# Token positions found one chunk earlier, nine more scatters inside attention, and a third of the first dense stage's low parts on GpSimd

### What does this kernel compute?

```python
x = x + attention(layernorm(x), ctx, ctx, mask)      # 32 x 128 tokens, width 128, 16 heads of 8
h = layernorm(x)                                     # 4096 tokens
rw = route(h)                                        # 64 experts, 8 of them per token, weights sum to 2.5
routed = einsum('eth,te->th', mlp_e(h), rw)          # each expert: 128 -> 88 -> 128, silu(gate) * up
out = x + routed + mlp_shared(h)                     # the shared expert: 128 -> 176 -> 128
```

### What does the change do?

Counting the experts and finding the ends of their slots moves from turns 1 and 3 of chunk 6 to turns 6 and 7 of chunk 5; positions and offsets move from turns 4 to 6 of chunk 6 to its turns 0 to 2. Nine of the 128 scatters are issued in chunk 6, beside the 28 in chunk 7, which leaves 91 instead of 100 for the first dense stage. There GpSimd takes the low part of each dense item with j % 3 == 2, which are 19 of the 60; VectorE had them all. In the last dense stage GpSimd has every second low part, as before.

```diff
-EARLY = (3, 3, 3, 4, 4, 4, 4, 3)
+EARLY = (0, 0, 0, 2, 2, 1, 2, 2, 3, 3, 3, 4, 4, 4, 4, 3)
...
         def by_pool(n):
             m, j = dense_at(n)
-            return n >= N_LAST and m is not None and j % 2 == 1
+            return m is not None and (n >= N_LAST and j % 2 == 1 or n < PLACE["group", 0] and j % 3 == 2)
...
-                    if not nxt:
-                        for e in range(sum(EARLY[:u]), sum(EARLY[:u + 1])):
+                    if isinstance(c, int) and c >= NC - 2:
+                        turn = NU * (c - NC + 2) + u
+                        for e in range(sum(EARLY[:turn]), sum(EARLY[:turn + 1])):
                             scatter(e // TK, e % TK)
...
+                    if isinstance(c, int) and c == NC - 3:
+                        if u == 6:
+                            count_tiles()
+                        if u == 7:
+                            find_ends()
                     if isinstance(c, int) and c == NC - 2:
+                        if u in (0, 1):
+                            make_keys(u)
                         if u == 1:
-                            count_tiles()
-                        if u == 3:
-                            find_ends()
-                        if u in (4, 5):
-                            make_keys(u - 4)
-                        if u == 5:
                             find_places()
-                        if u == 6:
+                        if u == 2:
                             keep_offsets()
```

More of the change, by code:

```diff
@@ L317, in before @@
                 kind = "last"
-                count = len(USES["head"]) + len(USES["first"]) + (NC - 3) * len(USES["second"]) + len(USES["inner"])
+                count = (len(USES["head"]) + len(USES["first"]) + (NC - 4) * len(USES["second"]) + len(USES["count"])
+                         + len(USES["inner"]))
             else:
-                kind = "inner" if isinstance(c, int) and c == NC - 2 else "second"
+                kind = {NC - 3: "count", NC - 2: "inner"}.get(c, "second") if isinstance(c, int) else "second"
                 count = len(USES["head"]) + len(USES["first"]) + (c - 1) * len(USES["second"])
+                if kind == "inner":
+                    count += len(USES["count"]) - len(USES["second"])
             return count + USES[kind].index(use)
@@ L837, in chunk @@
                     copy_rows(c, u)
-                    if isinstance(c, int) and c == NC - 2:
-                        if u == 1:
-                            copy_sums("count", n_sb[:, :], slice(0, NE), slice(0, 2), s_cn, 1)
-                        if u == 3:
-                            copy_sums("ends", end_sb[:, :], slice(0, NE), slice(0, 1), s_en, 1)
-                        if u in (4, 5):
-                            h = u - 4
-                            copy_sums("places", key[:, h * ST // 2:(h + 1) * ST // 2, :].rearrange("p i e -> p (i e)"),
-                                      slice(0, 128), slice(0, 512), s_po, h + 1)
-                        if u == 6:
+                    if isinstance(c, int) and c == NC - 3:
+                        if u == 6:
+                            copy_sums("count", n_sb[:, :], slice(0, NE), slice(0, 2), s_cn, 1)
+                        if u == 7:
+                            copy_sums("ends", end_sb[:, :], slice(0, NE), slice(0, 1), s_en, 1)
+                    if isinstance(c, int) and c == NC - 2:
+                        if u in (0, 1):
+                            copy_sums("places", key[:, u * ST // 2:(u + 1) * ST // 2, :].rearrange("p i e -> p (i e)"),
+                                      slice(0, 128), slice(0, 512), s_po, u + 1)
+                        if u == 2:
                             copy_sums("offsets", off_f, slice(0, 1), slice(0, NT), s_of, 1)
@@ L1114, in count_tiles @@
             def count_tiles():
-                dve.wait_ge(s_b6, after(NC - 2, "count"))
+                dve.wait_ge(s_b6, after(NC - 3, "count"))
                 dve.wait_ge(s_lists, 48)
@@ L1124, in find_ends @@
             def find_ends():
-                dve.wait_ge(s_b6, after(NC - 2, "ends"))
+                dve.wait_ge(s_b6, after(NC - 3, "ends"))
                 v.tensor_scalar(passed[:, :], tile_no, end_sb[:, 0:1], None, ALU.is_ge).then_inc(s_c2, 1)
@@ L1609, in chunk @@
                         attend(c - 1, CB - 1)
-                    if isinstance(c, int) and c == NC - 2:
[L1612 to L1618, removed]
+                    if isinstance(c, int) and c == NC - 3:
+                        if u == 6:
+                            count_experts(at("count"))
+                        if u == 7:
+                            find_ends(at("ends"))
+                    if isinstance(c, int) and c == NC - 2:
+                        if u in (0, 1):
+                            find_places(u, at(f"places{u}"))
+                        if u == 2:
                             find_offsets(at("offsets"))
```

### Where does the old version spend its time?

One profiled execution on the slowest core, in us unless ns is written; L12 is line 12 of the kernel. 1 busy time (PEld: TensorE's weight loads), 2 busy tenths in 40 slices (PEclk: granted clock), 3 DMA queues, 4 the chain that ended last, 5 costly groups with the idle time before them and its releaser, 6 DMA issues. The chain is left out here.

```text
span 909.4 us, 23353 instructions
## 1 busy us (share of the span) xinstructions
PE 817.5 (90%) x8125; PEld 520.7 (57%) x8125; DVE 737.5 (81%) x1497; ACT 538.9 (59%) x1022; POOL 504.6 (55%) x609
## 2 busy tenths in 40 slices
PE   4988898989888889879999999998999999999996
PEld 2555555555564555435555989998754544444443
DVE  1457876867777877899999899876889999989997
ACT  3556555555655446445565666666666666676664
POOL 6146656474663675777775000000288888888762
PEclk9999998989999989999999999999999999999999
DMA  5036546171720316711113999999511121111110
GB/s 156 21 98 176 140 121 193 46 214 38 205 59 26 143 50 89 117 48 48 50 48 80 188 224 244 221 236 218 139 36 39 38 62 39 48 40 50 48 31 24
DMA packets 160854, 93.01 MB, mean 102 GB/s; under 512 B 86454, under 2 KB 155254, under 8 KB 160502
## 3 DMA queue, kind: packets, MB, share of 16 engines
q1 hardware_dynamic: 152566, 74.95, 34.6%
q0 software_dynamic: 8192, 16.79, 6.7%
HBM read 28.01 MB, written 46.92 MB: 82 GB/s over the span
## 5 line engine op out<-in xcount | busy, mean ns | idle before, releaser
L904 ACT ACTIVATE v_z<-ps 128x512 f32<-128x512 f32 (+1 forms) x256 | 149.9, 586 | 69.3 <-PE ps L1743 41.1
L1676 PE MATMUL ps<-x2t_hi,w_hi 128*128 128x512 f16 x384 | 147.4, 384 | 10.6 <-DVE v_z L1224 7.5
L623 POOL DMA_INDIRECT slot_rows_in<-xrow,idx x128 | 131.8, 1030 | 38.5 <-issue 37.9
L1678 PE MATMUL ps<-x2t_hi,w_lo 128*128 128x512 f16 x384 | 146.0, 380 | 0.0
L690 POOL DMA_INDIRECT stage<-slot_rows_out,idx x128 | 127.9, 999 | 32.5 <-issue 28.2
L1677 PE MATMUL ps<-x2t_lo,w_hi 128*128 128x512 f16 x384 | 145.8, 380 | 0.0
L1224 DVE TENSOR_TENSOR v_z<-v_z,ps 128x512 f32<-128x512 f32 x176 | 119.8, 681 | 13.3 <-PE ps L1678 7.2
L1000 DVE TENSOR_REDUCE negmax<-ps 128x8 bf16<-128x1024 f32 x64 | 78.3, 1223 | 63.7 <-PE ps L1448 59.3
L679 POOL TENSOR_TENSOR sel_s<-w_in,sel_s 128x512 f16<-128x512 f32 x30 | 35.1, 1169 | 169.0 <-ACT sel_s L910 162.0
L1246 DVE TENSOR_TENSOR w_in<-v_z,ps 128x512 f32<-128x512 f32 x176 | 119.9, 681 | 3.3 <-POOL k_st L679 1.4
L910 ACT ACTIVATE sel_s<-w_in 128x512 f16<-128x512 f32 (+1 forms) x128 | 80.2, 626 | 69.7 <-DVE w_in L1246 66.8
(11 more groups left out here) (225 smaller groups left out, 1924.8 us busy)
## 6 DMA issues: line engine op xcount, KB each, us to landing
slot_rows_in<-zeros SPq DMA_DIRECT2D x16, 1024.0 KB, 9.0
w_in<-w_all_dram SPq DMA_DIRECT2D x48, 184.0 KB, 3.3
slot_rows_out<-x2tf SPq DMA_DIRECT2D x16, 256.0 KB, 2.7
slot_rows_out<-xn SPq DMA_DIRECT2D x16, 256.0 KB, 2.9
slot_rows_out<-o_t SPq DMA_DIRECT2D x16, 256.0 KB, 3.9
slot_rows_out<-v_st SPq DMA_DIRECT2D x16, 256.0 KB, 3.0
stage<-x_dram SPq DMA_DIRECT2D x8, 256.0 KB, 3.6
stage<-ctx_dram SPq DMA_DIRECT2D x8, 256.0 KB, 2.8
```

What stands on the lines that cost most here:

```text
L623: g.indirect_dma_start(xs[:, :], bass.IndirectOffsetOnAxis(ap=idx[:, done:done + 1], axis=0), xrow[:, i, :], None).then_inc(s_scat[done % ...
L904: a.activation(sg[rows, k, :], bank(k)[rows, :], ACT.Silu).then_inc(s_sg, 1)
L1676: t.matmul(out, w_hi[:, w_at], a, start=start, stop=False)
L1678: return t.matmul(out, w_lo[:, w_at], a, start=False, stop=stop)
```

### How long did it take before?

| what | us |
|---|---|
| median of 3 runs | 919.77 |
| lowest and highest | 915.31, 923.9 |
| the profiled execution | 911.25, its span 909.4 |
| PE busy | 817.5 |
| DVE busy | 737.5 |
| ACT busy | 538.9 |
| POOL busy | 504.6 |

### What happened to the run time?

The edit cost 1.3% of the run time.

The median went from 919.77 us (9 runs, 908.16 to 923.9) to 928.02 us (9 runs, 925.14 to 933.45). The ratio of the runs is 1.0129 with a 95% interval of 1.01 to 1.0159: the change makes the kernel slower. How much slower is less certain: the quotient of the two medians alone is 1.009, or 8.3 us, while the interval allows 9 to 15 us. The profiled executions took 911.25 and 925.85 us, their spans are 909.4 and 923.9 us, 14.5 us apart; their mean granted clocks, 0.981 and 0.982, are alike.

What follows compares the result with a forecast made beforehand. The prediction took GpSimd's full queue in the first dense stage, whose last scatter starts the groups, as the bound. 25 us of low parts less 12 of scatters, less 3, gave 10 us more: 919.8 + 10 = 930 us, range 916 to 938.

Steps and rivals of the forecast that it cites:

- slower by over 1%: Outcome case for the whole kernel: the change makes it slower by over 1%, chance 0.50.
- GpSimd was full: First dense stage: GpSimd has no slack despite 23.28 of 30 us busy; 0.30 us of issue follows each scatter.
- the group start hangs on the last scatter: End of first dense stage: the first group needs the last scatter, which comes 13 us later.
- VectorE's relief: First dense stage: 13 us at most off VectorE, not cashed in because TensorE waits for GpSimd's low parts.
- attention would gain and lose nothing: Attention: moved work stays the same and nine scatters fall into idle GpSimd time; nothing taken off.
- the low parts on GpSimd: First dense stage: 19 low parts come in at 1.17 us and about 0.16 us of issue, 25 us.
- 25 - 12 = 13 us: GpSimd, first dense stage: 25 us of low parts added, 12 us of nine scatters removed, 13 us more.
- the 3 us that it took off for shorter scatters: First dense stage: scatters may get somewhat shorter beside a less busy VectorE, 3 us off.
- VectorE's 13 us: First dense stage: 19 low parts of 0.69 us leave VectorE, 13 us at most.

### Why was the prediction right, and where its sum was not?

**The cause.** The kernel became slower because GpSimd issues its instructions in program order and had no room left in the first dense stage for the low parts (the float32 value minus its float16 high part) that the change gives it. There it issued 99 scatters (the indirect DMAs that put token rows into their slots) in 133.65 us before (360.52 to 494.17) and 90 scatters and 18 of the 19 low parts in 146.17 us after (359.01 to 505.18), 12.5 us more. The first expert group needs the rows of the last scatter, so it started 12.5 us later, counted from the first item of the stage (164.5 against 152.0 us). That the queue was the cause, and not the place of the low parts, is shown by a run of the whole change that left out 48 of the 128 scatters: with the low parts still on GpSimd it took 911.62 us instead of 928.02, while without them on GpSimd leaving out the same scatters changed nothing to speak of (914.56 against 913.46 us). That the slowing of VectorE by GpSimd's low parts was not the cause is shown by a run that moved only the low parts: it lost more (935.18 us) with less of that slowing (4.4 against 9.3 us).

**What held.** The forecast was 930 us, 10 us more than before, with slower by over 1% as the likeliest case; 928.02 us were measured, with a ratio of 1.0129 (the quotient of the medians is 1.009). That the number came so close is in part luck: by the profiles, taken at like clocks, the loss is 14.5 us, of which 12.5 lie in the dense stage where the forecast had 10, and the forecast had nothing for the rest. The reading that GpSimd was full although its busy time said 23.28 of 30 us held: the 0.30 us between two scatters never went away, and with the low parts added it finished later. That the group start hangs on the last scatter held: with only the low parts moved, scatters ended 19.7 us later and the first group product came 19.6 us later, both counted from the first item. That VectorE's relief would not be cashed in held, with TensorE waiting 10.6 us for GpSimd's low parts; the forecast left out that VectorE itself would wait 11.1 us for them. That attention would gain and lose nothing held within what was measured: with only the positions and nine scatters moved, the kernel took 913.46 us against 917.42 us, ratio 0.9968 (0.9935 to 1.0), and at like clocks it was within 1 us.

**The term that was mis-sized: the low parts on GpSimd.** They were put at 1.33 us each, 25 us for 19, on the reading that nothing removes the issue time behind a scatter. An elementwise instruction does: GpSimd started its low parts 0.02 us behind a scatter, and the next scatter 0.17 us behind a low part, so in a full queue one moves the next scatter by only 1.06 us. The 18 ahead of the last scatter make 19.1 us. On the other side the forecast had no term for waits of GpSimd. In the whole change it reached its first four low parts early and stood idle until their inputs were made, holding back the scatters behind them:

```profile
371.16 0.96 POOL L628 DMA_INDIRECT slot_rows_in<-xrow,idx  x1 [0.30 <-issue]
376.69 1.16 POOL L685 TENSOR_TENSOR sel_s<-w_in,sel_s 128x512 f16<-128x512 f32 x1 [4.57 <-issue]
```

The four waits are 4.57 + 0.57 + 1.35 + 1.40 = 7.9 us. With only the low parts moved they came to 3.1 us, so the rest goes with the nine scatters that had left. The stage's sum is then 19.1 us for the low parts, plus 7.9 of waits, minus 9 x 1.35 = 12.2 for the scatters that left, minus 1.8 because the other 90 took 1.026 us on average in this stage instead of 1.046: 13.0 us against 12.5 found. The forecast's 25 - 12 = 13 us came out near it because two errors offset each other, and the 3 us that it took off for shorter scatters were 1.8.

**VectorE's 13 us.** They were called the most that VectorE could give up. Beside the waits for GpSimd, two things take them away. First, TensorE needs 1.94 us for an item where VectorE's pace was 2.04 us. With 48 scatters left out, the low parts on GpSimd brought the first group product 0.5 us forward (150.0 against 150.5 us from the first item); the medians, 911.62 and 914.56 us, differ by more, but at equal granted clocks the runs do not. In those two kernels scatters still filled GpSimd for the first 83.6 and 69.6 us of the stage, and none had GpSimd free over the whole of it. Second, VectorE's other low parts became longer. Nine of the 48 that it kept in this stage took 1.17 to 2.18 us instead of 0.69, 9.3 us in all. Two of them beside GpSimd's, in the timeline after the change, VectorE first:

```profile
449.39 1.79 DVE L1243 TENSOR_TENSOR k_st<-w_in,q_st 128x512 f16<-128x512 f32 x1
...
463.50 1.79 DVE L1243 TENSOR_TENSOR sel_s<-w_in,sel_s 128x512 f16<-128x512 f32 x1
...
449.44 1.18 POOL L685 TENSOR_TENSOR k_st<-w_in,q_st 128x512 f16<-128x512 f32 x1
...
463.56 1.17 POOL L685 TENSOR_TENSOR sel_s<-w_in,sel_s 128x512 f16<-128x512 f32 x1
```

These two are longer by 1.10 us, near the 1.17 us of GpSimd's. All nine end 0.55 to 0.57 us behind the end of a low part of GpSimd, and GpSimd's own took 1.16 to 1.18 us, no longer than elsewhere: VectorE was the one held. The Trainium skill, SBUF — State Buffer, section Who interferes with whom, states that a VectorE instruction with two inputs in SBUF contends with a GpSimd instruction that reads SBUF, and that the order of issue decides which of the two is blocked. The trace agrees on the contention. On the order it does so in part, as far as recorded starts tell it: five of the nine records of VectorE start behind GpSimd's, but four start ahead of it, one of these by 0.45 us (485.84 against 486.29), and VectorE's is the long one each time. In this kernel the 9.3 us cost little, as GpSimd's queue set the pace; this is an argument from the pace, and no run took them away alone. With 48 scatters left out, only two of VectorE's low parts were longer than 0.70 us, by 1.1 us together.

**What is left over.** The span grew by 14.5 us, but the first group product came only 11.1 us later on the span's clock. The other 3.4 us come behind it; the trace shows 7.7 - 4.0 = 3.7 us of waits of group products for slot rows behind the first, against 2.6 - 0.44 = 2.2 us before, which is a little under half of it. The kernel with only the low parts moved has the same 3.4 us. But the three kernels whose groups did not start late also have 0.9 to 2.1 us more behind the first group product than the kernel before, so not all of it need hang on the late start. Where it comes from was not tested.

### What carries over to other kernels?

Judge the room on a queue by the distance from one start to the next, not by its busy share: scatters of 0.96 us that start every 1.26 us leave no room for one more, though the profile shows an engine at three quarters. Before work moves to an engine that also issues the DMAs for a later stage, find when that stage starts and what it waits for; here 0.44 us of wait told that the last scatter was already about to be the bound. And ask what the relieved engine can give at all: the next bound, TensorE's 1.94 us an item, lay 0.10 us below the old one. Last, compare runs at like granted clocks before reading 3 us out of two medians.

### What did the runs show of the hardware?

An elementwise instruction between two indirect DMAs on GpSimd cost 1.06 us of queue time though it ran 1.17 us: the gap is 0.30 us between two DMAs, 0.02 from a DMA to an elementwise instruction, and 0.17 from that to the next DMA. VectorE's subtraction of two SBUF operands rose from 0.69 to as much as 2.18 us beside GpSimd's and ended 0.55 to 0.57 us behind it in nine of nine cases; its products with one operand in PSUM (L1253 and L1231) took 0.68 us on average over the same stage, also where they ran beside GpSimd's low part (0.69 us at 376.87, beside 376.69).
